# Six layers of a graph network: edges counted with the first four quads of the normalisation, by one-hots made column by column

## What was changed

The 20 counting steps go with the first 4 quads (5 with each) instead of the first 10 (2 with each). In a step the three wide instructions over 6 columns, with broadcast operands, become 3 instructions for each column; the edge's two numbers and its self-loop flag are f32 scalars per partition, and the product with the flag is the second operation of one of them. The 18 remaining permutation steps are spread over the remaining quads two at a time, and the last four quads have none in their midst. GpSimd reads its registers between the gathers, and the waits for node_tab and for tables_ready move behind the start of layer 0.

```diff
-        A_MID = NQ // 2 - 3
-        A_COUNT = EC // (4 * CB)
+        A_COUNT = 2
+        A_MID = A_COUNT + 2
+        STEPS = EC // (2 * A_COUNT * CB)
...
-            for c in range(NT):
+            def next_of(c):
                 pool.indirect_dma_start(
...
+            for c in range(NT // 2):
+                next_of(c)
+            pool.wait_ge(quads_ready, 1)
+            qh, nh = first_heavy(pool)
+            qm, rounds_all = first_multi(pool)
+            general = is_general(pool)
+            rounds0 = pool.value_load(scal_i[0:1, 6:7], min_val=0, max_val=K - 1)
+            plain_quads = pool.value_load(scal_i[0:1, 7:8], min_val=0, max_val=NQ - 1)
+            for c in range(NT // 2, NT):
+                next_of(c)
...
-            pool.wait_ge(tab_stored, 16)
             pool.wait_ge(zero_rows, 16 * L)
-            pool.wait_ge(quads_ready, 1)
...
-            pool.wait_ge(tables_ready, 1)
-            units_all = all_units(pool)
...
             def stage_table(h):
 
+                pool.wait_ge(tab_stored, 16)
...
+                if l == 0:
+                    pool.wait_ge(tables_ready, 1)
+                    units_all = all_units(pool)
                 heavy_steps(l)
...
-            v.tensor_tensor(self_b[:, :], sf, df, ALU.is_equal)
...
-            v.tensor_tensor(da_b[:, :], af, e1, ALU.subtract)
-            link(v.scalar_tensor_tensor(db_b[:, :], e1, float(NT), bf, ALU.mult, ALU.add))
+            v.tensor_tensor(af, af, e1, ALU.subtract)
+            link(v.scalar_tensor_tensor(bf, e1, float(NT), bf, ALU.mult, ALU.add))
 
             def count_step(i, b):
                 if not isinstance(i, int) or i > 1:
                     dve.wait_ge(cnt_used, i - 1)
-                cols = ds(i * CB, CB)
-                v.tensor_tensor(oh_b[:, b, :, 0, :], bc_out(iota_b[0:EP, 0:NT], CB), bc_in(db_b[:, cols], NT),
-                                ALU.is_equal).then_inc(cnt_link, 1)
-                v.tensor_tensor(oh_a[:, b, :, :], bc_out(iota_b[0:EP, :], CB), bc_in(da_b[:, cols], P), ALU.is_equal)
-                dve.wait_ge(cnt_link, i + 1)
-                v.tensor_tensor(oh_b[:, b, :, 1, :], oh_b[:, b, :, 0, :], bc_in(self_b[:, cols], NT),
-                                ALU.mult).then_inc(cnt_built, 1)
+                for c in range(CB):
+                    one = slice(i * CB + c, i * CB + c + 1)
+                    v.tensor_scalar(oh_b[:, b, c, 0, :], iota_b[0:EP, 0:NT], bf[:, one], None, ALU.is_equal)
+                    v.tensor_scalar(oh_b[:, b, c, 1, :], iota_b[0:EP, 0:NT], bf[:, one], self_e[:, one], ALU.is_equal, ALU.mult)
+                    last = v.tensor_scalar(oh_a[:, b, c, :], iota_b[0:EP, :], af[:, one], None, ALU.is_equal)
+                last.then_inc(cnt_built, 1)
...
-                    count_step(4 * i + 2 * b, 0)
-                    scales(i, b)
-                    count_step(4 * i + 2 * b + 1, 1)
+                    for k in range(STEPS * (2 * i + b), STEPS * (2 * i + b + 1)):
+                        count_step(k, k % 2)
+                        if k % STEPS == 0:
+                            scales(i, b)
...
-            with dve.Fori(0, NQ // 2 - A_MID) as i:
+            with dve.Fori(0, NQ // 2 - A_MID - 2) as i:
                 for b in range(2):
                     moments(A_MID + i, b)
-                    for k in range(3):
-                        perm_step(2 + 6 * i + 3 * b + k, (b + k) % 2)
-                        if k == 0:
-                            scales(A_MID + i, b)
+                    perm_step(2 + 4 * i + 2 * b, 0)
+                    scales(A_MID + i, b)
+                    perm_step(3 + 4 * i + 2 * b, 1)
+            for i in range(NQ // 2 - 2, NQ // 2):
+                for b in range(2):
+                    moments(i, b)
+                    scales(i, b)
+            for b in range(2):
+                perm_step(NQ - 2 + b, b)
```

More of the change, by code:

```diff
@@ L60, in build_gnn @@
         N_CONSTS = 12
-        A_MID = NQ // 2 - 3
-        A_COUNT = EC // (4 * CB)
-        assert EC % (4 * CB) == 0 and A_COUNT + 2 == A_MID and NQ - 2 == 6 * (NQ // 2 - A_MID)
+        A_COUNT = 2
+        A_MID = A_COUNT + 2
+        STEPS = EC // (2 * A_COUNT * CB)
+        assert EC == 2 * A_COUNT * CB * STEPS and NQ == 4 + 4 * (NQ // 2 - A_MID - 2)
         diff_i = sb("diff_i", [P, P], I32)
@@ L98, in build_gnn @@
         e_i = sb("e_i", [EP, EC], I32)
-        da_b = sb("da_b", [EP, EC], BF16)
-        db_b = sb("db_b", [EP, EC], BF16)
-        self_b = sb("self_b", [EP, EC], BF16)
         oh_a = sb("oh_a", [EP, 2, CB, P], BF16)
@@ L195, in build_gnn @@
         cnt_done = sem("cnt_done")
-        cnt_link = sem("cnt_link")
         nodes_counted = sem("nodes_counted")
@@ L535, in _ @@
                            ntab[:, :, :].rearrange("p c t -> p (c t)")).then_inc(tab_stored, 16)
-            pool.wait_ge(tab_stored, 16)
             pool.wait_ge(zero_rows, 16 * L)
-            pool.wait_ge(quads_ready, 1)
-            qh, nh = first_heavy(pool)
-            qm, rounds_all = first_multi(pool)
-            general = is_general(pool)
             with pool.If(general > 0):
+                pool.wait_ge(tab_stored, 16)
                 pool.wait_ge(edges_loaded, 64)
@@ L933, in _ @@
             stage_x(0, 1)
-            rounds0 = pool.value_load(scal_i[0:1, 6:7], min_val=0, max_val=K - 1)
-            plain_quads = pool.value_load(scal_i[0:1, 7:8], min_val=0, max_val=NQ - 1)
             for l in range(L):
@@ L1400, in _ @@
             v.tensor_reduce(nsm[0:EP, 21:22], e1, AX.X, ALU.add)
-            with dve.Fori(1, A_COUNT) as i:
+            for i in range(1, A_COUNT):
                 counts(i)
```

## The program it belongs to

```python
def _L0(x, src, tgt):                       # three layers, and three more of a second kind
    cnt = segment_sum(ones, tgt); inv_cnt = 1.0 / maximum(cnt, 1.0)
    for i in range(3):
        agg = segment_sum(x[src], tgt) * inv_cnt
        h = agg @ W_l[i].T + x @ W_r[i].T + b[i]
        x = relu(layernorm(h) * ln_g[i] + ln_b[i]) + x
    return x

h = relu(layernorm(x));  x = x + _L0(h, src, dst)
h = relu(layernorm(x));  x = x + _L1(h, src, dst)   # h @ Ws_self[l] + neigh @ Ws_neigh[l] + bs[l], relu
```

## Baseline

| what | us |
|---|---|
| median of 3 runs (lowest, highest) | 2686.18 (2686.17, 2687.26) |
| the profiled execution, its span | 2686.09, 2684.3 |
| busy: TensorE, VectorE, ScalarE, GpSimd | 2312.4, 1672.9, 1160.6, 1018.9 |
| VectorE busy in 0 to 25, 25 to 50, 50 to 75, 75 to 100 us | 19.67, 13.20, 21.73, 22.58 |
| VectorE busy in 150 to 175, 175 to 200, 200 to 250 us | 23.08, 23.08, 4.14 |
| start of the first moments on VectorE | 8.65 |
| VectorE idle for the third quad's load | 11.38 |
| two TENSOR_SCALARs of 128x80 f32 without a scalar per partition (L1414, L1415), from start to start | 0.11 |
| the weights' sum on VectorE (L1524) starts | 132.66 |

### Its profile

The page is one execution under the profiler, slowest core; times in us unless marked ns, Lnnn a source line. Parts: engine busy times, 40 slices in busy tenths (PEclk is TensorE's granted clock), DMA queues, the critical chain, the costliest instruction groups (busy, mean ns, idle before and its releaser), DMA issues.

```text
span 2684.3 us, 49688 instructions
## 1 busy us (share of the span) xinstructions
PE 2312.4 (86%) x11146; PEld 1861.4 (69%) x11147; DVE 1672.9 (62%) x3239; ACT 1160.6 (43%) x2430; POOL 1018.9 (38%) x1216
## 2 busy tenths in 40 slices
PE   1162899898999998878899799999899999899898
PEld 1162677776787776656677578888688888777786
DVE  7882897666898777777666644444444444655454
ACT  3441555444565444667666533333333333212222
POOL 0285765655642210375554320221300310364433
PEclk9956999999999999999999899999999999999999
DMA  7742664433754533999998674644555633697553
GB/s 268 273 165 72 187 182 134 128 106 96 224 169 137 148 102 102 285 308 312 250 244 219 182 223 157 169 122 131 169 175 161 165 111 120 204 271 211 160 164 113
DMA packets 226527, 477.59 MB, mean 178 GB/s; under 512 B 30623, under 2 KB 32279, under 8 KB 221346
## 3 DMA queue, kind: packets, MB, share of 16 engines
q1 hardware_dynamic: 163986, 330.99, 36.6%
q0 software_dynamic: 62480, 145.96, 23.8%
HBM read 308.41 MB, written 168.92 MB: 178 GB/s over the span
## 4 chain that ended last, share of the span: by engine, by line
PE 51%; issue 12%; DMA 11%; DVE 10%; POOL 7%; ACT 4%; POOLq 2%; DVEq 1%; SPq 1%; ACTq 0%
PE bank L1070 14%; PE bank L1072 14%; PE bank L1071 14%; PE bank L1037 5%; POOL ntab L522 3%; PE bank L1063 3%; DMA XR<-h 2%; DMA XR<-in_x,astage 2%; DMA X<-h 2%; DVE V L1788 2%; DVE work L1712 2%; DMA X<-h,gstage 1%; DVE work L1754 1%; ACT xhi L1199 1%; DMA X<-in_x 1%
## 5 line engine op out<-in xcount | busy, mean ns | idle before, releaser
L1070 PE MATMUL bank<-W,xhi 128*128 128x512 f32 x1920 | 809.4, 422 | 11.0 <-DVE xlo L1701 10.9
L1072 PE MATMUL bank<-W,xlo 128*128 128x512 f32 x1920 | 765.2, 399 | 0.0
L1071 PE MATMUL bank<-W,xhi 128*128 128x512 f32 x1920 | 761.9, 397 | 0.0
L1701 DVE TENSOR_TENSOR xlo<-bank,xhi 128x512 fp32r<-128x512 f32 x480 | 330.4, 688 | 455.9 <-ACT xhi L1199 452.8
L1199 ACT CAST xhi<-bank 128x512 fp32r<-128x512 f32 x480 | 281.6, 587 | 767.5 <-PE bank L1037 765.4
L1754 DVE TENSOR_TENSOR work<-bank,bias 128x512 f32<-128x512 f32 x480 | 330.7, 689 | 263.0 <-PE bank L1072 255.8
L677 POOL DMA_INDIRECT G<-h,stage_i x192 | 194.2, 1012 | 731.7 <-DVE V L1788 687.9
L1070 PEld LDWEIGHTS bank<-W,xhi 128*128 128x128 f32 x1920 | 369.2, 192 | 86.0 <-DVE xlo L1701 14.5
L1072 PEld LDWEIGHTS bank<-W,xlo 128*128 128x128 f32 x1920 | 367.2, 191 | 85.4
L1037 PE MATMUL bank<-ident,X 128*128 128x128 f32 x1920 | 295.1, 277 | 148.4 <-DMA X<-h,gstage 60.0
L1071 PEld LDWEIGHTS bank<-W,xhi 128*128 128x128 f32 x1920 | 369.5, 192 | 63.0
(11 more groups left out here) (247 smaller groups left out, 2809.6 us busy)
## 6 DMA issues: line engine op xcount, KB each, us to landing
h<-OUT SPq DMA_DIRECT2D x400, 256.0 KB, 3.4
X<-h SPq DMA_DIRECT2D x400, 256.0 KB, 4.1
XR<-h SPq DMA_DIRECT2D x80, 256.0 KB, 5.8
x<-Y SPq DMA_DIRECT2D x80, 256.0 KB, 6.1
XR<-x SPq DMA_DIRECT2D x80, 256.0 KB, 3.7
X<-in_x SPq DMA_DIRECT2D x10, 1024.0 KB
XR<-in_x SPq DMA_DIRECT2D x10, 1024.0 KB, 6.9
h<-G SPq DMA_DIRECT2D x10, 1024.0 KB, 4.8
```

Source lines behind the costliest of these rows:

```text
L1070: mm(h, hi[:, c, :], W[:, w, c, :], start=first and c == 0, stop=False, skip_group_check=True)
L1071: mm(h, hi[:, c, :], W[:, w + 1, c, :], start=False, stop=False, skip_group_check=True)
L1072: last = mm(h, lo[:, c, :], W[:, w, c, :], start=False, stop=final and c == KC - 1, skip_group_check=True)
L1701: v.tensor_tensor(xlo[:, j % 2, :, :].rearrange("p c k -> p (c k)"), psT[j % 2][:, :], xhi[:, j % 2, :, :].bitcast(F32).rearrange("p c k - ...
```

## On the chip

About level: a run takes 0.47% less time than it did.

| | before | after |
|---|---|---|
| median of 16 runs, us | 2687.16 | 2675.62 |
| lowest to highest, us | 2683.31 to 2694.27 | 2665.72 to 2681.93 |
| ratio after to before, 95% interval | | 0.9953 (0.9942 to 0.9964) |
| span of the profiled execution, us | 2684.3 | 2678.8 |
| first gather of X for layer 0 starts, us | 245.92 | 233.92 |

The changed kernel is 11.5 us faster in the medians. The first gather of X for layer 0 starts 12.0 us earlier.

A forecast was written before the change was run, and what follows sets the result against it. The normalisation was to replace GpSimd's chain as the limit: fifth quad at 89 us, 50 us to the loop, 11 quads at 7.8 us, 11 us to the last store, about 236 us; layer 0 some 10 us earlier, 2675 us (2654 to 2687).

The forecast's parts named there:

- Where the change acts: Start of layer 0: GpSimd's 80 gathers and its work behind them set it; normalisation is done some 40 us before.
- The cost of a counting step: VectorE's counting: 18 small instructions replace three large ones, 3.2 us a step instead of 2.02, 64 us in all instead of 40.
- the fifth quad: VectorE after the counts: start 8.65 us, four moments 12, counts 64, scales and edge chain 4; its moments at about 89 us.
- The new limit: End of the normalisation: it takes over as the limit at about 236 us, and layer 0 starts some 10 us earlier.
- the eleven quads at the end: Normalisation behind the loop that follows the weights: 11 quads at 7.8 us.
- the last store: End of the normalisation: 11 us to this store, reached at about 236 us.
- GpSimd's share: GpSimd's work behind its gathers: 12 us, since one wait and the register loads have gone.
- GpSimd's own chain: GpSimd ahead of layer 0: first_i at 102 us, 113 us of gathers, 12 us behind them; could gather X at 227 us.
- After layer 0 starts: Rest of the kernel: layer 0 starts some 10 us earlier and nothing later changes.

## Afterwards

### Why the prediction was right in its sum, and what it left out

**The main cause.** The change brings the first gather of X for layer 0 from 245.92 to 233.92 us, and the kernel is 11.5 us faster in the medians, 0.9953 (0.9942 to 0.9964). Most of this comes from GpSimd's part of the change: registers read between the gathers, and the waits for node_tab and for tables_ready moved behind the start of layer 0. With that part alone, the kernel before gathered X from 237.71 us on and took 7.7 us less in the medians. With everything but that part, the early counts and the column one-hots moved the first gather only to 242.98 us and the time by nothing that can be measured (0.9996, 0.9979 to 1.0014). So in the traces GpSimd's part is worth 8.2 or 9.1 us and the early schedule 2.9 or 3.8, without or with the other. The last step, from GpSimd's part alone to the whole change, is 3.2 us in the medians, and the intervals (0.9955 to 0.9987 and 0.9942 to 0.9964) overlap. The early schedule gives so little because it pays for its column one-hots: with wide ones in their place it took 2655.74 us.

**Where the change acts: right.** The prediction said that GpSimd's chain (80 gathers from 115 us on, then the node table and register loads) set the start of layer 0, some 40 us behind the end of the normalisation. In the kernel before, GpSimd's tail shortened by itself (from node_tab to the first gather 3.1 us instead of 10.35) moved the first gather by 8.2 us, so it was the limit.

**The cost of a counting step: right in size, wrong in its working.** It was put at 3.2 us (0.15, 0.21 and 0.17 us for the three instructions) where three wide instructions took 2.02. Measured are 0.15, 0.21, 0.16 and 3.12 us. But of the 0.40 us from start to start at 512 elements the prediction took 267 ns for the elements, and called this the slope between 0.40 us and the 0.11 us at 80 elements. That slope gives 0.34 us for 512 elements and puts nothing on the scalar. No row of the trace before gives 267 ns, so the working is not confirmed by sizes that came out right. With the wide instructions put back in the early schedule, the fifth quad's moments came at 63.79 us instead of 86.30 and the kernel took 2655.74 us. So the column form costs about 20 us, and in the kernel before, with the counts still spread over ten quads, it made the kernel slower by 0.67% (0.49% to 0.85%). The Trainium skill, page "VectorE: DVE Perf Modes", section "The TRN2 errata", says that many small instructions each pay a fixed cost that a large one pays once; the trace agrees, with 0.52 us for the three instructions of one column against 2.02 / 6 = 0.34 us a column in the wide form.

**The new limit: right, with a second one beside it.** The prediction said that the normalisation would take over, with its last store done near 236 us. In the changed kernel GpSimd had issued the node table at 226.41 us and then waited 5.56 us for that store; it went on at 232.61 us and gathered X from 233.92 us on. So the sum was some 4 us too late: the fifth quad came at 86.3 us, not 89, and the eleven quads at the end took 7.6 us each, not 7.8, while from the last moments to GpSimd's going on it was 13.1 us where 11 stood for the last store. The prediction had no term for VectorE's work behind the normalisation (the last permutation steps, the biases, its register loads). TensorE waited for it last, by a flag raised behind it, and began layer 0 at 238.69 us instead of 249.48. With wide one-hots in the early schedule both came earlier together: the first gather by 23.2 us, TensorE's start by 23.1. So the late normalisation is the limit by either path; from the start of that gather to TensorE's it is 4.8 us in these two kernels and 3.3 to 4.2 us in the others, so waiting for the flag adds about 1 us.

**GpSimd's share: the step that failed.** The prediction put 12 us behind the gathers, a trim of some 6 us for one wait and the register loads; by its own sum the normalisation, at 236 us, would have hidden the untrimmed tail as well. It did not name the wait for tables_ready, a flag that VectorE raises when its tables, biases and register loads are done. With all of GpSimd's part put back, the first gather came 9.1 us later, at 242.98 us, and the gain in time was gone. With that wait alone put back ahead of layer 0, it came at 240.83 us instead of 233.92, and the median at 2681.69 us. In the kernel before this wait cost nothing: VectorE's last instruction on the biases ended at 206.8 us, and GpSimd came to the wait after it had issued the node table at 235.57 us. In the changed kernel the permutation ends later (positions ready at 230.8 us), the biases and VectorE's register loads follow it, and the flag rises at about 237.8 us. The wait became binding because of the schedule's change, and in the same edit it was moved out of the way. The rest of the part (the stored node table, register loads between the gathers) was worth 2.7 us there in the trace. The forecast of 2675 us took the normalisation as the only limit, which holds only with that wait moved; that it was met within 1 us is in part luck.

**GpSimd's own chain: two small misses.** The prediction had it free for X at 227 us. The gathers ran from 99.53 to 216.30 us, 116.8 us and not 113 (before: 113.5 from 114.99 to 228.54), and the last landed late: GpSimd idled 4.29 us for it, against 1.41 before. The other runs fall into the same two groups: 3.5 to 6.3 us in the five kernels with the early counts, 1.4 to 1.5 us in the three with the late ones. With the early counts the gathers end while the normalisation still loads and stores: 270 GB/s from 200 to 225 us, where the kernel before moved 46. That these collide is argued from this; no run changed the traffic alone. From node_tab at 226.41 us and 3.1 us behind it, as measured in the kernel before with GpSimd's part alone, X could have been gathered at 229.5 us (an estimate).

**After layer 0 starts.** The shift of 12.0 us is 11.6 us at the end of the second layer (last copy of X into XR at 1031.9 against 1043.5 us); in the profiled execution only 5.5 us of it are left at the end, while the medians of 16 runs differ by 11.5 us. A single profile is inside the scatter of the runs there. Why the kernel before with column one-hots lost 18 us where its first gather lost 11.4 stays open.

### What to carry to other kernels

Before an engine's wait is dismissed as satisfied long ago, find what raises its flag, and ask where that instruction ends in the new schedule: a wait worth nothing before was worth 6.9 us after the producer moved later. When work is pulled forward in a stage that shares one engine, count that engine's extra time against the stage's own end; here the 22 us that the column one-hots added were paid in full at the stage's end, and the early schedule with wide one-hots took 20 us less. A change of several parts needs each part run by itself: here the part that looked like a trim carried most of the gain. Cost small instructions by the distance from start to start, not by their durations.

### What the runs showed of the hardware

- A VectorE instruction of 125x80 bf16 with one scalar per partition started its successor 0.15 us later, one with two such scalars and a second operation 0.21 us later, and one of 128x80 f32 with no such scalar 0.11 us later. So each scalar seems to cost about 0.05 us; that is an estimate, as the element type and the number of operations changed with it, and no run separates them.
- By the Trainium skill, page "VectorE: DVE Perf Modes", section "The TRN2 errata", an instruction of FD elements from SBUF takes 58 + FD/Accel cycles at 0.96 GHz; with 4 for Accel that is an estimate of 0.08 us for 80 bf16 elements. For the f32 instruction without a scalar per partition, with 2 for Accel, it is an estimate of 0.10 us, and the trace agrees with 0.11 us from start to start; those with one or two, at 0.15 and 0.21 us, take longer than the formula.
- GpSimd's register loads between two of its indirect gathers cost nothing visible: in the kernel before, 112.6 us from the first start of 80 gathers to the last with them and without them. With the early counts it was 114.8 to 115.8 us with them (three kernels), 114.2 and 116.2 us without.
